# Grouped-query attention over 1665 keys: the tile of one key becomes key 0, made in four column strips

### What does this kernel compute?

```python
q = rms_norm((x @ Wq.T).reshape(b, 64, 16, 128), q_norm_w).transpose(0, 2, 1, 3)
kv_in = concatenate([context, x], axis=1)                       # 1601 + 64 rows
k = rms_norm((kv_in @ Wk.T).reshape(b, 1665, 4, 128), k_norm_w).transpose(0, 2, 1, 3)
v = (kv_in @ Wv.T).reshape(b, 1665, 4, 128).transpose(0, 2, 1, 3)
q, k = rope(q, draft_pos), rope(k, full_pos)
k, v = repeat(k, 4, axis=1), repeat(v, 4, axis=1)
probs = softmax(einsum("bhqd,bhkd->bhqk", q, k) * 128 ** -0.5)
out = einsum("bhqk,bhkd->bhqd", probs, v).reshape(b, 64, 2048) @ Wo.T
```

### What does the change do?

The tiles begin at key 1, so thirteen are full, and key 0 is a tile of its own at place 11 of the loop. Its values are made after trial step 27, as eight matmuls with 32 columns of weights (keys 0 to 31, of which only the first is used), one strip of 32 output partitions for each key head; ScalarE copies one row of each strip into v_lone, which is zero elsewhere. Its scores are four matmuls in the same strips, VectorE adds the peaks in four instructions of 32x256, ScalarE's exponential is 128x256, and the weighing is eight matmuls over all 128 rows. The value tiles behind the peaks are now two full ones. The wait for the twelfth copy stands ahead of the transposition of the peaks, which shares a bank with the values of key 0.

```diff
-    KEYS = [(k, min(P, ALL - k)) for k in range(0, ALL, P)]
+    LONE = 11
+    TILES_OF_KEYS = (ALL - 1) // P
+    KEYS = [(1 + k * P, P) for k in range(TILES_OF_KEYS)]
+    KEYS.insert(LONE, (0, 1))
+    PLACE = [j - (j > LONE) for j in range(len(KEYS))]
+    STRIP = 32
...
-    VALUES_BY_TRIAL = {1: 4, 5: 5, 9: 6, 13: 7, 17: 8, 21: 9, 25: 10, 29: 11}
-    VALUES_LAST = (12, 13)
+    VALUES_BY_TRIAL = {1: 4, 5: 5, 9: 6, 13: 7, 17: 8, 21: 9, 25: 10, 27: LONE}
+    VALUES_LAST = (LONE + 1, LONE + 2)
...
+                        if j == LONE:
+                            for g in range(KV):
+                                row = slice(STRIP * g, STRIP * g + 1)
+                                last = a.copy(v_lone[row, g, 0:D], misc_ps[row, 0:D])
+                            last.then_inc(v_copied.sem, 1)
+                            return
...
-                        now = prob[0:n, j % SLOTS, :, :]
+                        now = prob_lone[:, :] if j == LONE else prob[0:n, j % SLOTS, :, :]
...
+                        if j == LONE:
+                            for m in range(CH):
+                                for g in range(KV):
+                                    mm = pe.matmul(misc_ps[STRIP * g:STRIP * g + STRIP, 0:D], ctxT[:, m, 0:STRIP],
+                                                   wv[:, m, g * D:(g + 1) * D], start=(m == 0), stop=(m == CH - 1),
+                                                   skip_group_check=True)
+                            mm.then_inc(v_done.sem, 1)
+                            return
...
+                            if j == LONE:
+                                for g in (2 * half, 2 * half + 1):
+                                    mm = pe.matmul(big_ps[STRIP * g:STRIP * g + STRIP, 2 * (j % 2) + half, 0:2 * P],
+                                                   k_sb[:, g, 0:STRIP], q_sb[:, 4 * g:4 * g + 4, :], start=True, stop=True)
+                                mm.then_inc(score_done.sem, 1)
+                                continue
...
+                        if j == LONE:
+                            for i in range(PAIRS):
+                                mm = pe.matmul(pv_ps[:, i // 3, i % 3 * 129:i % 3 * 129 + 129],
+                                               prob_lone[:, i % 2 * P:(i % 2 + 1) * P], v_lone[:, i // 2, :],
+                                               start=False, stop=False, skip_group_check=True)
+                            mm.then_inc(pv_done.sem, 1)
+                            return
...
                     scores(0)
+                    pe.wait_ge(v_copied.sem, v_copied.at(b, LONE + 1))
                     pe.wait_ge(neg_peak_done.sem, neg_peak_done.at(b))
+                    pe.sem_inc(paused.sem, 1)
                     pe.transpose(misc_ps[:, 0:P], neg_peak[:, :], K.ident[:, :]).then_inc(peak_turned.sem, 1)
                     scores(1)
-                    pe.wait_ge(v_copied.sem, v_copied.at(b, VALUES_LAST[0]))
...
+                            if j == LONE:
+                                for g in (2 * half, 2 * half + 1):
+                                    rows = slice(STRIP * g, STRIP * g + STRIP)
+                                    last = v.tensor_tensor(prob_lone[rows, :], big_ps[rows, 2 * (j % 2) + half, 0:2 * P],
+                                                           peak_rows[rows, half, g % 2 * 256:g % 2 * 256 + 256], ALU.add)
+                                last.then_inc(shifted.sem, 1)
+                                continue
```

More of the change, by code:

```diff
@@ L1056, in context_gqa @@
         q_low = S.sb("q_low", [P, H, SEQ], BF16)
-        v_sb = S.sb("v", [P, len(KEYS), KV, D + 1])
+        v_sb = S.sb("v", [P, TILES_OF_KEYS, KV, D + 1])
+        v_lone = S.sb("v_lone", [P, KV, D + 1])
+        prob_lone = S.sb("prob_lone", [P, 2 * P])
         peaks = S.sb("peaks", [P, len(COLS), PAIRS])
@@ L1087, in context_gqa @@
         consts_set = S.sig("consts_set", per=4)
-        ones_set = S.sig("ones_set", per=2)
+        ones_set = S.sig("ones_set", per=4)
         paused = S.sig("paused")
@@ L1226, in _ @@
                 g.memset(neg_peak[:, :], 0.0).then_inc(ones_set.sem, 1)
+                g.memset(v_lone[:, :, :], 0.0).then_inc(ones_set.sem, 1)
+                g.wait_ge(ones_set.sem, ones_set.at(0, 3))
+                for k in range(KV):
+                    last = g.memset(v_lone[STRIP * k:STRIP * k + 1, k, D:D + 1], 1.0)
+                last.then_inc(ones_set.sem, 1)
                 with g.Fori(0, BATCH) as b:
@@ L1295, in copy_values @@
                         a.wait_ge(v_done.sem, v_done.at(b, j + 1))
-                        a.copy(v_sb[0:n, j, :, 0:D], value_bank(j)[0:n, :].rearrange("p (g d) -> p g d", g=KV)).then_inc(v_copied.sem, 1)
+                        if j == LONE:
[4 more added lines that the diff above has]
+                            return
+                        a.copy(v_sb[0:n, PLACE[j], :, 0:D], value_bank(j)[0:n, :].rearrange("p (g d) -> p g d", g=KV)).then_inc(v_copied.sem, 1)
                     def power(n):
@@ L1382, in _ @@
                 pe.wait_ge(blocks_set.sem, blocks_set.at(0, 2))
-                pe.wait_ge(ones_set.sem, ones_set.at(0, 2))
+                pe.wait_ge(ones_set.sem, ones_set.at(0, 4))
                 def unit(b, u):
@@ L1477, in weigh @@
                             pe.wait_ge(v_copied.sem, v_copied.at(b, len(KEYS)))
+                        if j == LONE:
[5 more added lines that the diff above has]
+                            return
                         for i in range(PAIRS):
                             mm = pe.matmul(pv_ps[:, i // 3, i % 3 * 129:i % 3 * 129 + 129], prob[0:n, j % SLOTS, i, :],
-                                           v_sb[0:n, j, i // 2, :], start=(j == 0 and i % 3 == 0),
+                                           v_sb[0:n, PLACE[j], i // 2, :], start=(j == 0 and i % 3 == 0),
                                            stop=(j == len(KEYS) - 1), skip_group_check=True)
@@ L1558, in _ @@
                     angle_step(0, k)
-                v.wait_ge(ones_set.sem, ones_set.at(0, 2))
+                v.wait_ge(ones_set.sem, ones_set.at(0, 4))
                 v.wait_ge(blocks_set.sem, blocks_set.at(0, 2))
```

### What does the profiler show before the change?

The page is one execution under the profiler, slowest core; times in us unless marked ns, Lnnn a source line. Parts: engine busy times, 40 slices in busy tenths (PEclk is TensorE's granted clock), DMA queues, the critical chain, the costliest instruction groups (busy, mean ns, idle before and its releaser), DMA issues. The chain is left out here.

```text
span 2099.2 us, 38176 instructions
## 1 busy us (share of the span) xinstructions
PE 1795.8 (86%) x13990; PEld 1204.4 (57%) x13998; DVE 1273.5 (61%) x2463; ACT 899.5 (43%) x1485; POOL 558.9 (27%) x555
## 2 busy tenths in 40 slices
PE   5788787888666877699999999999999999999457
PEld 2455554555435664438567485683855838658244
DVE  6466446555525764586665856648567486574574
ACT  5455653566334432263352633526335263352223
POOL 5033312331213340060421504206033060330110
PEclk9999998999877998699999998989989899898678
DMA  4775377455830003120110101102011020110200
GB/s 133 161 192 131 96 163 184 113 131 129 211 121 15 9 16 144 58 66 32 53 64 20 65 31 57 59 20 65 31 53 64 5 80 31 44 40 0 68 16 26
DMA packets 91561, 157.53 MB, mean 75 GB/s; under 512 B 12185, under 2 KB 82744, under 8 KB 90683
## 3 DMA queue, kind: packets, MB, share of 16 engines
q1 hardware_dynamic: 58074, 103.16, 15.1%
q10 hardware_dynamic: 33376, 52.79, 11.6%
HBM read 132.88 MB, written 23.05 MB: 74 GB/s over the span
## 5 line engine op out<-in xcount | busy, mean ns | idle before, releaser
L1606 DVE TENSOR_TENSOR gqa_work<-gqa_big_ps,gqa_work 128x512 f32<-128x512 f32 x224 | 152.4, 689 | 135.0 <-PE gqa_big_ps L1466 118.8
L1479 PEld LDWEIGHTS gqa_pv_ps<-gqa_v,gqa_work 128*128 128x128 f32 (+1 forms) x1792 | 215.1, 191 | 9.0 <-issue 3.5
L1479 PE MATMUL gqa_pv_ps<-gqa_v,gqa_work 128*128 128x129 f32 (+1 forms) x1792 | 218.0, 275 | 0.0
L1365 ACT ACTIVATE gqa_work<-gqa_work 128x1024 f32<-128x1024 f32 x112 | 118.4, 1057 | 227.3 <-DVE gqa_work L1606 227.3
L1466 PE MATMUL gqa_big_ps<-gqa_q,gqa_k 128*128 128x256 f32 (+1 forms) x896 | 213.0, 381 | 0.0
L1402 PE MATMUL gqa_big_ps<-gqa_weights_ctxT,gated_weights_wqk 128*128 128x416 f32 (+1 forms) x512 | 199.3, 529 | 11.2 <-DVE gqa_by_sin L1578 11.2
L1430 PE MATMUL gqa_pv_ps<-gated_weights_wv,gqa_weights_ctxT 128*128 128x512 f32 x416 | 198.5, 600 | 6.1 <-ACT gqa_v L1296 6.1
L1578 DVE SCALAR_TENSOR_TENSOR gqa_by_sin<-gqa_big_ps,gqa_norm_w,gqa_sin 64x416 f32<-64x416 f32 (+2 forms) x292 | 193.5, 663 | 6.8
L1466 PEld LDWEIGHTS gqa_big_ps<-gqa_q,gqa_k 128*128 128x128 f32 (+1 forms) x896 | 155.2, 183 | 32.1 <-DVE gqa_work L1606 6.9
L1232 POOL TENSOR_TENSOR gqa_q<-gqa_q,gqa_by_sin 128x512 f32<-128x512 f32 x16 | 20.3, 1269 | 575.0 <-DVE gqa_by_sin L1578 575.0
L1589 DVE TENSOR_REDUCE gqa_peaks<-gqa_big_ps 128x1 f32<-128x416 f32 (+1 forms) x256 | 134.1, 583 | 43.3 <-PE gqa_big_ps L1452 43.3
(11 more groups left out here) (424 smaller groups left out, 3244.3 us busy)
## 6 DMA issues: line engine op xcount, KB each, us to landing
cross_k_stack<-cross_k_spread ACTq DMA_DIRECT2D x32, 672.0 KB, 13.6
gqa_work<-gqa_rstd_rows SPq DMA_DIRECT2D x24, 832.0 KB, 4.9
cross_k_stack<-cross_k_spread ACTq DMA_DIRECT2D x32, 528.8 KB, 9.8
gqa_weights_ctxT<-in_ctxT SPq DMA_DIRECT2D x7, 1601.0 KB, 6.5
cross_k_spread<-cross_k_parts SPq DMA_DIRECT2D x24, 448.0 KB, 6.5
cross_k_spread<-cross_k_parts SPq DMA_DIRECT2D x24, 352.5 KB, 2.7
gqa_pos<-in_pos SPq DMA_DIRECT2D x10, 800.5 KB, 4.2
gqa_work<-gqa_rstd_rows SPq DMA_DIRECT2D x8, 834.0 KB, 4.2
```

The lines of the kernel that those rows point to most:

```text
L1365: a.activation(now, now, ACT.Exp).then_inc(prob_done.sem, 1)
L1479: mm = pe.matmul(pv_ps[:, i // 3, i % 3 * 129:i % 3 * 129 + 129], prob[0:n, j % SLOTS, i, :], v_sb[0:n, j, i // 2, :], start=(j == 0 and i ...
L1606: v.tensor_tensor(prob[0:n, j % SLOTS, 4 * half:4 * half + 4, :].rearrange("p i k -> p (i k)"), big_ps[0:n, 2 * (j % 2) + half, :], peak_r ...
```

### How long did it take before?

| | |
|---|---|
| median of 3 runs | 2100.24 us (2096.96 to 2111.49) |
| profiled execution, its own time | 2100.95 us |
| its span | 2099.2 us |
| TensorE matmul busy | 1795.8 us, 86% |
| VectorE busy | 1273.5 us, 61% |
| ScalarE busy | 899.5 us, 43% |
| GpSimd busy | 558.9 us, 27% |
| scores of the key tiles (L1466), matmul | 213.0 us |
| weighing (L1479), matmul | 218.0 us |
| values (L1430), matmul | 198.5 us |
| additions of the peaks (L1606), VectorE | 152.4 us |

### What was predicted before the run?

TensorE was taken to set the pace in the key-tile loop, VectorE nearly to bound the trials. Eight batches times (1.2 us scores + 0.4 us trials) gave 13 us less, so 2087 us, range 2077 to 2096.

### Faster or slower?

Faster: a run takes 3.1% less time than it did.

The changed kernel takes 2035.51 us (median of 4 runs, 2033.13 to 2039.63) against 2098.6 us before: ratio 0.9691, 95% interval 0.9654 to 0.9727. That is 63 us less where 13 us were forecast. The profiled execution spans 2037.9 us, 61.3 us less than the one of before.

What follows compares the result with a forecast made beforehand.

Steps and rivals of the forecast that it cites:

- The scores: In the key-tile loop: key 0's four strip matmuls take 0.55 to 0.65 us, about 1.2 us less in each batch.
- The weighing: In the key-tile loop: weighing stays at eight matmuls per tile, so no gain.
- The trials: Trial stage before the transposition: values save TensorE about 1.2 us, but VectorE nearly bounds it; about 0.4 us a batch.
- The way to the other side: Slower case: strips do not overlap, and the copy of key 0's values delays the transposition 0.5 us a batch; 2104 us.

### Why was the prediction wrong?

**The main cause.** The kernel takes 2035.51 us instead of 2098.6 us, and some 39 of these 63 us are TensorE's clock. In the kernel before, the tile of one key came last in the loop, so that eight matmuls with a single row of weights stood right ahead of the next batch's query projections. In six of eight batches the clock then fell to 1.2 GHz within these projections, and the stretch from them to the end of the output projection took 18.31 us instead of 11.79 us: 6 x 6.5 = 39 us. The change moves that tile to place 11, ends the loop with full tiles, and gives the one key's weighing 128 rows; the stretch then takes 11.7 us in all eight batches, at a clock of 1.00. Three runs show that it is this and not the strips. With only the order of the tiles changed, the kernel took 2058.54 us against 2097.69 us for the kernel before. With the old order and only the last weighing read over 128 rows, 127 of its rows of values being zero, it took 2052.57 us. With the new kernel's last weighing cut to one row the slow stretches came back in seven of eight batches, 2064.57 us against 2035.51 us.

**The step that failed: the sum had only work in it.** The prediction added 1.2 us for the scores and 0.4 us for the trials, times eight, 13 us, and took the rest of the batch to stay as it was; the clock of what follows the loop was put at nothing, without a reason. The runs showed 39 us there. The profile before held the missing term. Its row of granted clocks showed nines and eights among the later batches, and windows over the tails (from the query projections to the end of the output projection) would have shown 18.31 us beside 11.79 us for the same instructions. That a stretch with TensorE busy from end to end had two lengths was not looked for. The range, 2077 to 2096 us, missed almost wholly for that reason: with the 39 us of the clock added back the result would stand at about 2075 us, 2 us below its lower end. The work alone gave 19 us instead of 13, and 3.5 us by the profiles lie ahead of this attention, in code that the change does not touch.

**The scores: right.** Four strips side by side were estimated at 0.55 to 0.65 us from the sums of squares; they take 0.57 us, instead of 1.81 us. The Trainium skill, TensorEngine Tiling (Array Packing), Tiling Modes, Key Properties, says that different tiles of the array work in parallel; the trace agrees, eight records in 0.64 us.

**The weighing: no gain was forecast, 0.4 us came.** The three last weighings went from 5.75 to 5.37 us a batch. In the kernel before, where weighings with one row of weights, or the scores with one column, meet weighings with 128, single records start 0.20 to 0.21 us after the one ahead instead of 0.11 us. The changed kernel has no one-row weighing, so this part goes; the loop gained 1.6 us a batch, not 1.2. The same section of the Trainium skill says that a change of the tiling mode drains the engine. The trace is in line with it, at about 0.1 us a record, if a single row or column of weights counts as a mode of its own, which no run here shows.

**The trials: right in kind.** The prediction counted only VectorE's gap at one full values tile, 0.4 us, since VectorE nearly bounds that stage. That gap of 0.34 us went, and from the start of the last six reductions to the transposition of the peaks 3.91 us (946.89 to 950.80) became 3.43 us (943.19 to 946.62), 0.5 us. The values in strips save TensorE more than 1 us, but VectorE bounds that stage, as was said. From the first query projection to the start of the loop batch 0 gained 0.9 us in all, 0.7 us of it up to the transposition and 0.2 us behind it; a whole batch gained 1.6 us more in the loop, 2.5 us over its length (126.62 to 124.16 us), where 1.6 were forecast.

**The way to the other side: it did not come.** The prediction's way to a slower kernel was strips that do not overlap and a wait for the one key's values that holds the transposition back by 0.5 us a batch. The strips overlap, and the four copies of the one key's values end at 945.03 us, ahead of the transposition that waits for them (946.62 us).

**What stays open.** The first two batches of the kernel before have the one-row weighing and no fall, so where in time it lies plays a part too; the runs do not show which instant decides. The query projections are not needed for a fall to begin: with only the order of the tiles changed, the clock fell in two batches during the full weighings behind the one-row weighing, and each time it was back before the projections began. Why it stays down longer where the projections follow the one-row weighing at once is not shown. Nor do the runs part the single row of weights from the two changes between one row and 128 rows that come with it: reading the weighing over 128 rows removes both.

### What carries over to other kernels?

Before a change is summed up from durations, set the same stretch of all iterations side by side with its granted clock: two lengths for the same instructions, with TensorE busy throughout, are a cost of their own, here 39 us beside 19 us of work. A remainder tile with one row of weights takes as long as a full one and may also cost the clock of what follows. Let its weighing read all rows, with zeros for the values that do not exist; or put full tiles behind it, which with two of them left two short falls of about 1.6 us instead of six of 6.5 us. Small matmuls in column strips cost about a third of what they cost one after the other, but the gain counts only where TensorE ends the stage.

### What did the runs show of the hardware?

TensorE's clock fell from 2.4 to 1.2 GHz without an idle gap: the slow stretch of 18.31 us (query projections to output projection, behind a weighing with one row of weights) has 18.31 us of matmul busy time at a mean clock of 0.63. Eight matmuls ahead of it decide, by the rows of their weights and not by their length: their records follow each other 0.11 us apart with one row as with 128, and with 128 rows in them, nothing else changed, no tail was slow and the kernel took 2052.57 us instead of 2097.69 us. The 127 added rows were multiplied by zeros and added nothing to the result, and still the clock stayed up. The Trainium skill, TensorE: Matmul & The Clock Gate, Why this matters for your kernels, asks that there be no long idle gaps between bursts of matmuls, to keep the clock. Here there was none, and the clock fell all the same, so that for this case the measurement decides and the advice is not enough. The same page's Part 1, The HAM clock gate, gives two states of this gate, half and full; the traces agree, with 0.50 and 1.00 in the windows of 2 us that lie within one level.
